# First attention of a four-stage decoder kernel: causal mask of the probabilities by a GpSimd select instead of triangle products, and a new layout of the extra contraction rows

### Which function is being tuned?

```
h = _layernorm(x, ln1_w, ln1_b)
qkv = (h @ qkv_w + qkv_b).reshape(B, T, 3, H, HD)
q, k, v = [qkv[:, :, i].transpose(0, 2, 1, 3) for i in range(3)]
attn = jnp.einsum('bhtd,bhsd->bhts', q, k) * scale
causal = jnp.triu(jnp.ones((T, T), bool), 1)
attn = jnp.where(causal[None, None], neg, attn)
attn = jnp.where(tgt_mask[:, None, None, :], neg, attn)
attn = jax.nn.softmax(attn, axis=-1)
sa = jnp.einsum('bhts,bhsd->bhtd', attn, v).transpose(0, 2, 1, 3).reshape(B, T, C)
x = x + sa @ proj_w + proj_b
...
```

### What does the change do?

The second pass no longer adds the triangle. Behind the exponential of each diagonal step GpSimd sets the 4 x 128 probabilities of the diagonal block to zero where the key lies behind the query, and the value product of that step waits for it. The query stack's row of ones and the key stack's row of the mask move to row 96, the maxima to rows 97 to 99; the first pass contracts over 97 rows, the second over 100. With that no clearing is needed, ScalarE's two fills at the start fall away, and 4 rows are copied to the other stacks instead of 32. GpSimd's order is set unit by unit: selects, one bias addition in each of the first four groups, the split of the next group's maxima.

```
-        sp.dma_start(k[99:100], e.mask_dram[n // 4:n // 4 + 1]).then_inc(done, 16)
+        sp.dma_start(k[96:97], e.mask_dram[n // 4:n // 4 + 1]).then_inc(done, 16)
...
-    def clear(n):
-        pool.wait_ge(s2_made, N2 * (n - STACKS + 1))
-        pool.memset(qs[n % STACKS][96:99], 0.0).then_inc(rows_cleared, 1)
...
+    masked_steps = [i for i, (half, kt) in enumerate(VALUES) if start_of(half, kt) == kt * P]
...
+    def cut_step(n, i):
+        pool.wait_ge(exp_made, n * N2 + last_unit[i] + 1)
+        first = probs[(n * N3 + i) % KEPT][:, :, 0:P]
+        pool.affine_select(out=first, in_=first, compare_op=ALU.is_ge, fill=0.0, base=0,
+                           pattern=[[0, 4], [1, P]], channel_multiplier=-1).then_inc(cut, 1)
...
+    split_at = lambda n: min(u for u in range(G * N2) if tops_before(u + 1) >= N1 * (n + 1))
+    cuts = 0
     split(0)
+    pool.wait_ge(top_split, 4)
+    for n in range(G):
+        for step in range(N2):
+            for i in masked_steps:
+                if last_unit[i] == step:
+                    cut_step(n, i)
+                    cuts += 1
+            if step == half_end[0] and n < 4:
+                pool.wait_ge(cut, cuts)
+                bias(n)
+            if n + 1 < G and split_at(n + 1) == n * N2 + step:
+                pool.wait_ge(cut, cuts)
+                split(n + 1)
+                pool.wait_ge(top_split, 4 * (n + 2))
...
-                ins = te.matmul(dst[:, x * pitch + c0:x * pitch + c1], q[:, j, t * P:(t + 1) * P],
-                                k[:, j, c0:c1], start=True, stop=not diagonal)
+                ins = te.matmul(dst[:, x * pitch + c0:x * pitch + c1], q[0:TOP_ROWS, j, t * P:(t + 1) * P],
+                                k[0:TOP_ROWS, j, c0:c1], start=True, stop=not diagonal)
...
-        ins = te.matmul(dst[:, x * width:(x + 1) * width], k[:, j, kt * P:(kt + 1) * P],
-                        q[:, j, c0:c0 + width], start=True, stop=not diagonal)
-        if diagonal:
-            ins = te.matmul(dst[:, x * width:x * width + P], tri_bf[:], e.ident_bf[:],
-                            start=False, stop=True)
+        ins = te.matmul(dst[:, x * width:(x + 1) * width], k[0:ROWS, j, kt * P:(kt + 1) * P],
+                        q[0:ROWS, j, c0:c0 + width], start=True, stop=True)
...
     te.wait_ge(exp_made, n * N2 + last_unit[i] + 1)
+    if i in masked_steps:
+        te.wait_ge(cut, len(masked_steps) * n + masked_steps.index(i) + 1)
...
-    act.activation(qs[0][rows], one(rows, [3, 4, T]), ACT.Identity, scale=0.0).then_inc(rows_set, 1)
-    act.activation(ks[0][rows], one(rows, [3, 4, T]), ACT.Identity).then_inc(rows_set, 1)
```

More of the change, by code:

```diff
@@ L80, in part_attention0 @@
         PRODUCTS = ((0, 0), (0, 1), (1, 0), (1, 1), (0, 2), (2, 0))
+        TOP_ROWS, ROWS = 97, 100
         qs = [sb(f"q_stack{i}", [P, 4, T], BF16) for i in range(STACKS)]
@@ L109, in part_attention0 @@
         stack_in = [sem(f"stack_in{i}") for i in range(STACKS)]
-        rows_set, rows_copied, rows_cleared = sem("rows_set"), sem("rows_copied"), sem("rows_cleared")
+        rows_set, rows_copied = sem("rows_set"), sem("rows_copied")
         x_in = [sem(f"x_in{i}") for i in range(4)]
@@ L122, in part_attention0 @@
             sem(n) for n in ("s1_made", "s1_free", "top_split", "top_out", "top_in"))
+        cut = sem("cut")
         s2_made, exp_made, pv_made, raw_made, turned, inverted, sa_made = (
@@ L169, in tops @@
                 sp.wait_ge(top_out, 16 * (n + 1))
-                sp.dma_start(qs[n % STACKS][96:99], e.top_dram[n % 2].rearrange("s (j t) q -> s j (t q)", j=4)
+                sp.dma_start(qs[n % STACKS][TOP_ROWS:ROWS], e.top_dram[n % 2].rearrange("s (j t) q -> s j (t q)", j=4)
                              ).then_inc(top_in, 16)
@@ L206, in _ @@
                 sp.dma_start(dst, src(rows96)).then_inc(ctx_in, 16)
-            sp.wait_ge(rows_set, 4)
+            sp.wait_ge(rows_set, 2)
             for n in (1, 2):
-                sp.dma_start(qs[n][96:128], qs[0][96:128]).then_inc(rows_copied, 16)
-                sp.dma_start(ks[n][96:128], ks[0][96:128]).then_inc(rows_copied, 16)
+                sp.dma_start(qs[n][96:ROWS], qs[0][96:ROWS]).then_inc(rows_copied, 16)
+                sp.dma_start(ks[n][96:ROWS], ks[0][96:ROWS]).then_inc(rows_copied, 16)
             sp.wait_ge(mask_made, 1)
@@ L280, in _, with bias @@
                     low(f)
-            split(0)
[L282 to L295, removed]
+            def cut_step(n, i):
[3 more added lines that the diff above has]
+                                   pattern=[[0, 4], [1, P]], channel_multiplier=-1).then_inc(cut, 1)
+            def bias(i):
+                if i == 0:
+                    pool.wait_ge(e.proj_in, 48)
+                    pool.wait_ge(h_made, TILES // 2)
+                x = e.x[:, 4 * i:4 * i + 4, :]
+                pool.tensor_tensor(out=x, in0=x, in1=e.proj_brep[:].unsqueeze(1).to_broadcast([P, 4, C]),
+                                   op=ALU.add).then_inc(bias_added, 1)
+                pool.wait_ge(bias_added, i + 1)
+            split_at = lambda n: min(u for u in range(G * N2) if tops_before(u + 1) >= N1 * (n + 1))
+            cuts = 0
+            split(0)
+            pool.wait_ge(top_split, 4)
[12 more added lines that the diff above has]
+                        pool.wait_ge(top_split, 4 * (n + 2))
         @block.tensor
@@ L303, in tops @@
                     te.wait_ge(stack_in[n % STACKS], 13 * 16 * (n // STACKS + 1))
-                    if n >= STACKS:
-                        te.wait_ge(rows_cleared, n - STACKS + 1)
                 if i == 0:
@@ L336, in unit @@
                 c0, width = start_of(half, kt), width_of(half, kt)
-                diagonal = c0 == kt * P
                 for x, j in enumerate(heads):
-                    ins = te.matmul(dst[:, x * width:(x + 1) * width], k[:, j, kt * P:(kt + 1) * P],
-                                    q[:, j, c0:c0 + width], start=True, stop=not diagonal)
-                    if diagonal:
-                        ins = te.matmul(dst[:, x * width:x * width + P], tri_bf[:], e.ident_bf[:],
-                                        start=False, stop=True)
+                    ins = te.matmul(dst[:, x * width:(x + 1) * width], k[0:ROWS, j, kt * P:(kt + 1) * P],
+                                    q[0:ROWS, j, c0:c0 + width], start=True, stop=True)
                 ins.then_inc(s2_made, 1)
@@ L509, in _ @@
             dve.memset(qs[0][96:128], 1.0).then_inc(rows_set, 1)
-            dve.memset(ks[0][96:128], 0.0).then_inc(rows_set, 1)
+            dve.memset(ks[0][96:128], 1.0).then_inc(rows_set, 1)
             moments_of(0)
@@ L597, in _ @@
             act.wait_ge(power_set, 3)
-            act.wait_ge(rows_set, 2)
             one = lambda rows, shape: e.ones[rows, 0:1].unsqueeze(2).to_broadcast(shape)
-            rows = slice(96, 99)
-            act.activation(qs[0][rows], one(rows, [3, 4, T]), ACT.Identity, scale=0.0).then_inc(rows_set, 1)
-            act.activation(ks[0][rows], one(rows, [3, 4, T]), ACT.Identity).then_inc(rows_set, 1)
             act.activation(e.v_all.rearrange("p b g t j d -> p (b g t j) d")[:, :, 16:32], one(slice(0, P), [P, 256, 16]),
```

### What did one profiled run look like?

One profiled execution on the slowest core, in us unless ns is written; L12 is line 12 of the kernel. 1 busy time (PEld: TensorE's weight loads), 2 busy tenths in 40 slices (PEclk: granted clock), 3 DMA queues, 4 the chain that ended last, 5 costly groups with the idle time before them and its releaser, 6 DMA issues. The chain is left out here.

```text
span 2225.7 us, 27002 instructions
## 1 busy us (share of the span) xinstructions
PE 2055.6 (92%) x10558; PEld 1227.9 (55%) x10558; DVE 1132.0 (51%) x2011; ACT 947.8 (43%) x1443; POOL 750.6 (34%) x504
## 2 busy tenths in 40 slices
PE   5989998798988989999999999999999999999997
PEld 3544443586766854444544454445445867666675
DVE  4666662625354456756555555555553243535353
ACT  5356666233334325555355535553555422222221
POOL 1212100203223116666566656665561011212121
PEclk9999999899998979999999999999999999999999
DMA  7723331000000020200000000000000600000000
GB/s 155 138 31 46 45 55 56 27 1 1 1 1 1 1 64 1 67 1 1 1 1 1 1 1 1 1 1 1 1 1 20 166 16 0 10 1 9 0 10 10
DMA packets 48206, 52.76 MB, mean 24 GB/s; under 512 B 14730, under 2 KB 38988, under 8 KB 47668
## 3 DMA queue, kind: packets, MB, share of 16 engines
q1 hardware_dynamic: 48084, 51.11, 11.1%
HBM read 41.24 MB, written 8.80 MB: 22 GB/s over the span
## 5 line engine op out<-in xcount | busy, mean ns | idle before, releaser
L1844 POOL TENSOR_TENSOR total<-total,pr 128x1024 f32<-128x1024 f32 x183 | 444.1, 2427 | 232.5 <-ACT pr L2054 215.7
L2054 ACT ACTIVATE pr<-sc 128x1024 f32<-128x1024 f32 x256 | 259.8, 1022 | 267.0 <-PE sc L1720 262.4
L1865 DVE TENSOR_REDUCE pmax<-ring 128x1 f32<-128x512 f32 x512 | 314.5, 684 | 98.3 <-PE ring L1668 98.3
L1720 PE MATMUL sc<-q_full,k_full 64*128 64x512 f32 x1024 | 294.9, 589 | 0.0
L1738 PE MATMUL o<-pr,v_pair 128*64 128x512 f32 x1024 | 247.7, 605 | 0.0
L1668 PE MATMUL ring<-k_round,q_round 64*128 64x512 f32 x512 | 214.3, 569 | 5.8 <-DVE k_round L1859 2.0
L629 ACT ACTIVATE probs<-s 128x512 f32<-128x512 f32 (+1 forms) x304 | 163.6, 575 | 106.1 <-PE s L342 59.0
L1029 POOL TENSOR_TENSOR c_scores<-c_scores,c_total 128x1024 f32<-128x1024 f32 (+1 forms) x48 | 77.0, 1614 | 312.9 <-DVE c_total L985 312.9
L1668 PEld LDWEIGHTS ring<-k_round,q_round 64*128 64x128 f32 x512 | 78.7, 190 | 137.3 <-DVE pmax L1865 115.3
L463 DVE TENSOR_REDUCE row_max<-s 128x1 f32<-128x640 f32 (+3 forms) x128 | 127.5, 1021 | 51.3 <-PE s L324 51.1
L1720 PEld LDWEIGHTS sc<-q_full,k_full 64*128 64x128 f32 x1024 | 128.9, 191 | 25.8 <-issue 16.8
(11 more groups left out here) (344 smaller groups left out, 3515.2 us busy)
## 6 DMA issues: line engine op xcount, KB each, us to landing
qk_dram<-qk_parts SPq DMA_DIRECT2D x32, 192.0 KB, 2.7
q_stack<-qk_dram SPq DMA_DIRECT2D x48, 128.0 KB
k_stack<-qk_dram SPq DMA_DIRECT2D x48, 128.0 KB
x<-in_x SPq DMA_DIRECT2D x4, 512.0 KB, 7.7
region<-in_L_xattn_mlp_w SPq DMA_DIRECT2D x2, 1024.0 KB, 7.0
region<-in_L_xattn_ff_w SPq DMA_DIRECT2D x1, 2048.0 KB, 19.0
out<-region SPq DMA_DIRECT2D x8, 256.0 KB, 2.2
region<-in_L_xattn_sa_wo SPq DMA_DIRECT2D x1, 1024.0 KB, 8.3
```

The source lines that it names most:

```text
L1720: ins = te.matmul(s2[at % 2][:, j], kf[n % 2][head[j], keys], qf[n % 2][head[j], halves[half]], start=False, stop=True)
L1844: pool.tensor_tensor(out=total[half][:], in0=other[:], in1=probs[at % KEPT][:], op=ALU.add).then_inc(sums, 1)
L1865: dve.tensor_reduce(part_max[:, j, t, half:half + 1], ring[bank_of_max(i)][:], AX.X, ALU.max).then_inc(s1_free, 1)
L2054: act.activation(probs[here % KEPT][:], s2[at % 2][:], ACT.Exp).then_inc(s2_free, 1)
```

### How fast was the old version?

| | |
|---|---|
| time, median of 3 | 2226.89 us |
| profiled execution: time, span | 2227.47 us, 2225.7 us |
| granted TensorE clock, mean share | 0.966 |
| PE busy in the span | 2055.6 us (92%) |
| DVE, ACT, POOL busy | 1132.0 (51%), 947.8 (43%), 750.6 (34%) us |
| 180 to 220 us: PE, DVE, ACT, POOL busy of 40 us | 37.73, 27.28, 25.37, 11.57 |
| 260 to 300 us: the same | 37.20, 27.75, 25.48, 4.90 |
| 340 to 380 us: the same | 32.93, 3.98, 28.17, 1.79 |

### What did the forecast say?

No engine full in the attention loop; products, exponentials and three score banks pace each other, TensorE the more frequent last releaser. 2226.9 - 9 - 1.5 + 1 = about 2217 us, range 2208 to 2228.

### Faster or slower?

Run time stayed within half a per cent, down by 0.31%.

The changed kernel took 2219.21 us (median of 6 runs, 2217.16 to 2223.05) against 2226.23 us for the kernel before on the same chips (6 runs); the ratio is 0.9969 with a 95% interval of 0.9957 to 0.9981, about 7 us less. TensorE's granted clock over the whole span is the same (0.965 against 0.966); in the loop it is 0.86 and 0.89 over the first 13 to 14 us and 1.00 from the first output to the last in both.

The account below looks back on a forecast made before the run.

Parts of the forecast that it names:

- The products: Attention loop: dropping 256 triangle products at about 55 ns frees 14 us of TensorE, about 9 us of it counted.
- The start without ScalarE's two fills: Kernel start: without fills of 3.61 + 3.59 us the first normalised copy waits for transposes; about 2 us, 1.5 counted.
- The select that masks the probabilities: Attention loop: 64 GpSimd selects of 0.6 to 0.9 us, roughly fitting in the three units' distance; 1 us charged in all.
- The clears on GpSimd: Kernel start: the 3.5 us clears cost nothing in the kernel before, so nothing was counted for dropping them.
- The strongest other way: Attention loop: selects near 1.155 us hold TensorE some 0.4 us before 64 value steps; +26 - 15, about 2238 us; slower 0.12.

### Why was the prediction right in the sum and wrong in two of its terms?

The forecast was 2217 us, from terms that add up to 9.5 us less; measured were 2219.21 us, about 7 us less. The main cause is the one that it named: in the attention loop TensorE no longer issues the 256 products that added the causal triangle to the key-by-query scores, and that is worth 9.2 us. With the new rows and no select the loop, from the first key-by-query product (the second pass) to VectorE's last output, took 265.08 us with these products and 255.90 us without.

- *The products: 14 us on TensorE, of which about 9 come through.* Right: 54 ns a product make 13.9 us, and 9.2 came through, since TensorE often waits for other engines. That the share came out so close is in part luck, as the prediction gave no working for 9 out of 14. With maxima and exponentials over half of the columns, so that TensorE waits less, the products cost 1.74 us a group of 32, 54 ns each; at full length removing them shortens a group by only 1.17 us (34.29 to 33.12). The rest goes into waits; how it divides between those for VectorE's maxima and those for ScalarE's exponentials was not separated. One place shows it, four second-pass products of 128 columns and the first-pass (query-by-key) products that follow, with the end of the maxima that they wait for, before and after:

```profile
248.24 1.23 DVE L467 TENSOR_REDUCE row_max<-s 128x2 f32<-128x1024 f32 x1 [0.64 <-PE s L324]
...
249.03 0.22 PE L339 MATMUL s<-q_stack,k_stack 128*128 128x128 bf16 x1
...
249.52 0.45 PE L321 MATMUL s<-k_stack,q_stack 128*128 128x512 bf16 x2
```

```profile
242.52 1.23 DVE L484 TENSOR_REDUCE row_max<-s 128x2 f32<-128x1024 f32 x1 [0.63 <-PE s L343]
...
243.09 0.39 PE L357 MATMUL s<-q_stack,k_stack 100*128 100x128 bf16 x4
243.80 0.45 PE L340 MATMUL s<-k_stack,q_stack 97*128 97x512 bf16 x2 [0.33 <-DVE row_max L484]
```

  In both kernels the first-pass products start 0.05 us behind the end of VectorE's maxima (249.47 and 243.75 us). Before, the four triangles filled the time up to there; after, TensorE stands 0.33 us for the bank, so the step takes 0.71 instead of 0.49 us. The trace before has neighbouring 128-column products 55 to 56 ns apart. The price of one product agrees with the Trainium skill, "TensorE: Matmul & The Clock Gate", section "Back-to-back issue gap", whose isolated gap for 128 columns is about 56 ns. The same section's sustained figure of 81 ns for a load and a product in turn is not what this trace shows; the 55 to 56 ns were measured with a weight load before each product.

- *The start without ScalarE's two fills: 1.5 us.* It gave 2.1 in these two traces: the first query product moved from 21.43 to 19.34 us, and the second pass's first product from 115.20 to 113.06. The first of these repeats to 0.01 us in all traced kernels with the old and the new start; the second does not. With the new start the second pass began anywhere from 112.2 to 114.0 us, with the old at 115.2 and 115.6, so whether later waits took a part back isn't shown.

- *The select that masks the probabilities: 1 us in all, as the value product comes three steps behind the exponential.* This step failed. Its duration was well estimated (0.637 us, forecast 0.6 to 0.9), and in the middle groups it is hidden, where first-pass products stand between: a group takes 33.18 us with it and 33.12 without. But the prediction carried that over to the end of the loop, where no first pass is left to run beside the second. There a value product stands close behind a second-pass product that was itself held by the exponential, and the select is a further link. The changed kernel (start, us, engine):

```profile
338.09 0.34 PE L357 MATMUL s<-q_stack,k_stack 100*128 100x384 bf16 x1 [0.36 <-ACT probs L642]
338.17 0.64 POOL L286 TENSOR_SCALAR_AFFINE_SELECT probs<-probs 128x512 f32<-128x512 f32 x1 [2.63 <-ACT probs L642]
...
338.95 1.07 PE L370 MATMUL o<-probs,region 128*32 128x512 f32 x8 [0.52 <-POOL probs L286]
```

  and the same place with the select and its wait taken out:

```profile
338.69 0.34 PE L351 MATMUL s<-q_stack,k_stack 100*128 100x384 bf16 x1 [0.36 <-ACT probs L634]
338.96 1.06 PE L362 MATMUL o<-probs,region 128*32 128x512 f32 x8
```

  From the second-pass product to the value product it is 0.86 us with the select and 0.27 without. Over the last stretch, from VectorE's last output but three to its last, that made 46.80 us instead of 43.87, 2.9 us, where the removed products had saved only 1.4; with the new rows' 0.1 us the stretch ended 1.6 us slower than before the change. In the whole loop the select cost 3.25 us. Selects left in GpSimd's order but on other data and awaited by nobody cost 0.13 us, so it is the wait and not GpSimd's work.

- *A term that the prediction left out: the shorter contraction.* It put nothing for the products over 97 and 100 rows in place of 128. They cost something as they stand among others: the kernel before with nothing changed but a contraction over rows 0 to 99 in both passes needed 34.27 us a group instead of 34.08, and the whole new layout without select and with the products put back a loop of 265.08 instead of 263.62 us, 1.5 us more. It isn't the lower count by itself (last section): 128-column products over 100 rows that follow one another start 55 ns apart, and 58 to 59 ns only next to a change between 128 and 100 rows. The triangle products contract over 128 rows, so a part of these 1.5 us left together with them.

- *The clears on GpSimd cost nothing.* Right: with the shorter contraction a group took 34.27 us with the clears and 34.29 in the new layout, which drops them.

- *The strongest other way, a select near 1.155 us that holds TensorE at all 64 value steps that need one (2238 us).* It did not come about: the select was 0.637 us, and a wait of TensorE for it shows at four value steps, 1.7 us in all. Its sum took off 15 us for products and start, where the forecast's own terms give 10.5.

The sum from the traces: start -2.1, products -9.2, select +3.25, rows +1.5, together -6.6 us at the end of the loop (372.21 against 378.82). The three terms of the loop are differences along one chain of runs (before, rows alone, products out, select in), so they add up by construction. The forecast's -9 - 1.5 + 1 missed by 2.25 us of select, nearly all at the end of the loop, and by 1.5 us of rows; a start 0.6 us better in these traces and 0.2 us more from the products took a part of it back.

### What carries over to other kernels?

When a new link is put between two engines, look for the stretch with the least other work beside it, here the last turns of a software pipeline, and charge it there by itself: a select of 0.637 us cost 0.06 us a group while another pass ran beside it, and 2.9 us in all at the end. Work taken from an engine that often waits pays only where it does not wait afterwards; a pair of runs with the other engines' work cut short, with and without the product, separates its price on the engine (54 ns) from what is left of it (1.17 of 1.74 us a group). Read that price from the distance between starts, not from overlapping durations: the profile had 220 ns for each product.

### What was not expected of the hardware?

Next to a change between 128 and 100 contraction rows, products are issued slightly slower than in a series of one count. In the kernel before, all over 128 rows, neighbouring 128-column products start 55 or 56 ns apart. With the contraction of the score products alone cut to 100 rows and the triangle products left at 128, one series of eight, loads between them, took 0.47 us in place of 0.44, 59 ns each. The lower count by itself does not do it: in the changed kernel four second-pass products over 100 rows stand behind a triangle product of the first pass over 128, and from that one on the starts lie 58 to 59, 58 to 59, 55 and 55 ns apart, in all 13 such places of the trace. So the longer distances go with the change and end behind it. Why it costs this was not found, and no run here gives all neighbours one lower count. The duration of a single product (0.22 us) shows nothing of it.

A weight load shows no difference, 98 ns in the median at 97, 100 and 128 rows, 128 columns each. On that load the trace agrees with the Trainium skill, "TensorE: Matmul & The Clock Gate", section "LDWEIGHTS (loading the stationary operand)", by which its time goes by the columns and not by the contraction's rows.
